# One pipelined program for the first layer's attention, with the expert weights split on GpSimd, and a scan stage that sums its states transposed

**Profile.** The page is one execution under the profiler, slowest core; times in us unless marked ns, Lnnn a source line. Parts: engine busy times, 40 slices in busy tenths (PEclk is TensorE's granted clock), DMA queues, the critical chain, the costliest instruction groups (busy, mean ns, idle before and its releaser), DMA issues. The chain is left out here.

```text
span 2190.9 us, 35893 instructions
## 1 busy us (share of the span) xinstructions
PE 1801.7 (82%) x14362; PEld 1173.0 (54%) x14362; DVE 1305.4 (60%) x1725; ACT 1015.0 (46%) x1759; POOL 732.3 (33%) x464
## 2 busy tenths in 40 slices
PE   2699689779879969889988899587888988768987
PEld 1467358457547727667766678134444444413555
DVE  4644544554364459899898996246655445434775
ACT  5445445545544545545555554224444444421433
POOL 0057046235405617567756768012210000000000
PEclk9699699779869959999999999659989788975997
DMA  5000000000000010000000000000000000000000
GB/s 218 6 1 1 6 5 1 6 6 0 6 6 1 1 58 1 1 1 1 1 1 1 1 1 1 30 1 2 1 2 1 1 1 1 2 0 1 4 10 11
DMA packets 4846, 21.93 MB, mean 10 GB/s; under 512 B 656, under 2 KB 1808, under 8 KB 3216
## 3 DMA queue, kind: packets, MB, share of 16 engines
q1 hardware_dynamic: 4688, 19.63, 2.5%
HBM read 18.58 MB, written 1.05 MB: 9 GB/s over the span
## 5 line engine op out<-in xcount | busy, mean ns | idle before, releaser
L1468 POOL TENSOR_TENSOR mb_hc<-mb_st,mb_cr 128x1024 f32<-128x1024 f32 x128 | 315.7, 2472 | 189.1 <-DVE mb_st L1558 165.3
L1558 DVE TENSOR_TENSOR_SCAN mb_st<-mb_da,psum 128x1024 f32<-128x1024 f32 x128 | 290.4, 2278 | 44.9 <-PE psum L1247 34.7
L1271 PEld LDWEIGHTS psum<-mb_hc,pack_const 128*128 128x128 f32 x2048 | 256.9, 199 | 31.0 <-issue 25.3
L1271 PE MATMUL psum<-mb_hc,pack_const 128*128 128x128 f32 x2048 | 263.5, 284 | 0.0
L1130 POOL TENSOR_TENSOR ffn_hl<-ffn_h,ffn_hh 128x512 fp32r<-128x512 f32 x128 | 164.8, 1289 | 140.3 <-ACT ffn_hh L1034 140.0
L913 POOL TENSOR_TENSOR moe_hl<-moe_h,moe_hh 128x512 fp32r<-128x512 f32 x64 | 82.6, 1316 | 338.6 <-ACT moe_hh L902 338.6
L1075 DVE SCALAR_TENSOR_TENSOR ffn_h<-psum,pack_ffn,ffn_s 128x512 f32<-128x512 f32 x128 | 95.7, 750 | 156.0 <-ACT ffn_s L1044 151.1
L1247 PE MATMUL psum<-mb_dg,mb_dut 64*128 64x256 f32 x1024 | 154.6, 422 | 28.7 <-DVE mb_st L1558 28.3
L1384 ACT ACTIVATE mb_da<-mb_dt,decay 128x512 f32<-128x512 f32 x256 | 169.4, 712 | 0.3 <-DVE mb_st L1558 0.2
L1330 ACT ACTIVATE mb_cr<-psum 128x512 f32<-128x512 f32 x128 | 76.0, 594 | 178.4 <-PE psum L1256 172.4
L1044 ACT ACTIVATE ffn_s<-psum,pack_ffn 128x512 f32<-128x512 f32 x128 | 87.9, 689 | 111.7 <-PE psum L638 111.6
(11 more groups left out here) (372 smaller groups left out, 3859.3 us busy)
## 6 DMA issues: line engine op xcount, KB each, us to landing
landed<-pack_experts_dram SPq DMA_DIRECT2D x8, 1024.0 KB, 8.1
pack_cross<-pack_cross_dram SPq DMA_DIRECT2D x1, 3086.0 KB, 10.0
pack_setup<-pack_setup_dram SPq DMA_DIRECT2D x1, 1313.0 KB, 6.8
Xin<-xT_dram SPq DMA_DIRECT2D x5, 256.0 KB, 2.7
pack_last<-pack_last_dram SPq DMA_DIRECT2D x1, 1088.5 KB, 5.2
out_dram<-tokens SPq DMA_DIRECT2D x4, 256.0 KB, 2.0
pack_mamba<-pack_mamba_dram SPq DMA_DIRECT2D x1, 894.0 KB, 8.9
pack_const<-pack_const_dram SPq DMA_DIRECT2D x1, 631.5 KB, 4.0
```

The lines of the kernel that those rows point to most:

```text
L1271: ins = matmul(k.ps[6 + t][:, p * PAIR:(p + 1) * PAIR], w["ident"], parts[:, :, t, n, :], start=False, stop=i >= 2 * SLOTS - GN and n == G ...
L1468: nc.gpsimd.tensor_tensor(four(hC[:, u % STR, :]), four(st[:, u % STR, :]), by, ALU.mult).then_inc(read, 1)
L1558: nc.vector.tensor_tensor_scan(st[:, u % STR, :][:, way], a[:, way], x[:, way], 0.0, ALU.mult, ALU.add).then_inc(ran, 1)
```

**Starting point.**

| | us |
|---|---|
| median of 3 runs (lowest, highest) | 2192.2 (2190.62, 2194.01) |
| the profiled execution, its time | 2192.7 |
| the profiled execution, its span | 2190.9 |
| PE busy in the span | 1801.7 |
| DVE busy | 1305.4 |
| ACT busy | 1015.0 |
| POOL busy | 732.3 |

**Computes.**

```python
# layer 0, attention (8 heads, 64 tokens a sequence; the weights are folded ahead into 96 wide queries and keys)
query_r = _pope((c_q @ W_qr).reshape(B_, L_, N_HEAD, D_ROPE), angles_q)   # softplus, then a rotation
key_r = _pope(kr_sel, angles_k)
scores = (einsum(q_c, k_c) + einsum(q_r, key_r)) * scale
attn = jax.nn.softmax(scores, axis=-1)
out = einsum(attn, v) ... @ W_out
# layer 0, experts (after the attention): relu experts by given gates, then a top-2 expert FFN
# layer 1, attention: a two-way selective scan, 256 channels, 16 states
x = silu(causal_conv(x)); dt = softplus(dt_proj(x_dbl) + bias)
h = exp(dt * A) * h + (dt * u) * B          # one step per token, per state
y = einsum('bdn,bn->bd', h, C) + D * u      # summed over the 16 states
out = (y * silu(z)) @ out_proj
```

**Change tried.** The first attention becomes one program for all four chunks ahead of the loop, 16 units (a pair of sequences each) in a software pipeline of 29 slots: in one slot TensorE makes the queries of the unit four ahead, the scores of the unit two ahead, the transposes of the unit one behind and the weighted sums of the unit two behind, and a quarter of the work of a later chunk's keys, latent and values. The rotation's multiplication goes to GpSimd. The experts' weights are split there as well, two pieces of 512 columns a slot. The loop keeps the two expert stages. In the scan stage the multiplied states are written in another order and summed by transposes that accumulate in PSUM, so that the sums are turned and have to be turned back; VectorE's copies from PSUM and the bias addition go to ScalarE, the product dt*u and the memset to GpSimd, some operands come from PSUM instead of SBUF, and the slots of the side work are laid out anew.

```diff
-SPLIT = 2048
-LANDINGS = 4
+PIECE = 512
+LANDINGS = 3
...
-def split_experts(k, where):
...
-            for c in range(pieces):
-                act.wait_ge(k.loaded[f"experts{c}"], 16)
-                nc.scalar.activation(piece(k.high, c), k.landed[:, c % LANDINGS, :], ACT.Copy).then_inc(high, 1)
...
-                nc.vector.tensor_tensor(piece(k.low, c), k.landed[:, c % LANDINGS, :], piece(k.high, c).bitcast(F32),
-                                        ALU.subtract).then_inc(low, 1)
...
+    def steps_in(g):
+        x, i = divmod(g + 6, NU)
+        unit = [(g + 4, "q0"), (g + 4, "q1")] if 0 <= g + 4 < UNITS else [None, None]
+        return [(x, ("key", "lat", "fold", "val")[i]) if 0 <= x < NCH else None] + unit
...
+        bank = lambda s: k.ps[(1, 5, 6)[step[s] % 3]]
+        bankA, bankT = k.ps[7], k.ps[2]
+        scores = k.ps[0][:, 0:W]
...
+            def put(s):
+                n, (x, kind) = step[s], s
+                if n >= 3:
+                    was = order[n - 3]
+                    if is_soft(was):
+                        pe.wait_ge(raised, soft_of[was] + 1)
+                    else:
+                        pe.wait_ge(copied, copy_of[was] + 1)
...
+            for u in SLOTS:
+                a, b, c = steps_in(u)
+                v, i = divmod(u - 6, NU)
+                if 0 <= u - 1 < UNITS:
+                    turn(u - 1)
+                if 0 <= v < NCH and i == 1:
+                    center(v)
+                if 0 <= v < NCH and i == 2:
+                    mean(v)
+                if a:
+                    put(a)
+                if 0 <= u + 2 < UNITS:
+                    score(u + 2)
+                if b:
+                    put(b)
+                if 0 <= u - 2 < UNITS:
+                    weigh(u - 2)
+                if c:
+                    put(c)
+                if 0 <= v < NCH and i == 0:
+                    mix_heads(v)
...
+                    act.wait_ge(bounded, n + 1)
+                    nc.scalar.activation(soft[:, n % 3, :], soft[:, n % 3, :], ACT.Exp).then_inc(expd_soft, 1)
+                    copy(dst, src[64:96, :])
+                    act.wait_ge(expd_soft, n + 1)
+                    nc.scalar.activation(soft[:, n % 3, :], soft[:, n % 3, :], ACT.Ln, bias=1.0).then_inc(logd, 1)
...
+            for u in SLOTS:
+                a, b, c = steps_in(u)
+                v, i = divmod(u - 6, NU)
+                if 0 <= u - 3 < UNITS:
+                    copy_mixed(u - 3)
+                if 0 <= u - 1 < UNITS:
+                    copy_turned(u - 1)
+                if a:
+                    get(a)
+                if 0 <= u + 1 < UNITS:
+                    exp(u + 1)
+                if 0 <= v < NCH and i == 1:
+                    square(v)
+                if 0 <= v < NCH and i == 2:
+                    root(v)
+                if b:
+                    get(b)
+                if c:
+                    get(c)
...
+                nc.gpsimd.tensor_tensor(groups(dst), groups(soft[:, n % 3, :]), table, ALU.mult).then_inc(spun, 1)
+            def split(n):
+                pool.wait_ge(landed[n % LANDINGS], 16 * (n // LANDINGS + 1))
+                nc.gpsimd.tensor_copy(piece(k.high, n), landing(n)).then_inc(high, 1)
+                pool.wait_ge(high, n + 1)
+                nc.gpsimd.tensor_tensor(piece(k.low, n), landing(n), piece(k.high, n).bitcast(F32), ALU.subtract).then_inc(low, 1)
+            done = 0
+            for u in SLOTS:
+                for s in steps_in(u):
+                    if is_soft(s):
+                        spin(s)
+                if u >= -4:
+                    for n in range(done, min(PIECES, done + 2)):
+                        split(n)
+                    done = min(PIECES, done + 2)
...
+            def lift(s):
+                n = soft_of[s]
+                dve.wait_ge(logd, n + 1)
+                tt(soft[:, n % 3, :], bank(s)[0:64, :], soft[:, n % 3, :], ALU.max).then_inc(raised, 1)
...
+            def lower(u):
+                dve.wait_ge(scored, u + 1)
+                if u >= 3:
+                    dve.wait_ge(turned, u - 2)
+                tops = top[:, u % 2, :]
+                link(nc.vector.tensor_reduce(tops, groups(scores), AX, ALU.max))
+                tt(groups(prob[:, u % 3, :]), groups(scores), spread(tops, SEQ), ALU.subtract).then_inc(lowered, 1)
+            def norm(u):
+                all_, part = groups(prob[:, u % 3, :]), whole[:, u % 2, :]
+                dve.wait_ge(expd, u + 1)
+                link(nc.vector.tensor_reduce(part, all_, AX, ALU.add))
+                link(nc.vector.reciprocal(part, part))
+                tt(all_, all_, spread(part, SEQ), ALU.mult).then_inc(weighed, 1)
...
-                parts = hC[:, u % STR, :].rearrange("p (b t n l) -> p b t n l", b=2, t=2, n=GN)
+                parts = hC[:, u % STR, :].rearrange("p (t n c) -> p t n c", t=2, n=GN)
                 for t in range(2):
                     for n in range(GN):
-                        ins = matmul(k.ps[6 + t][:, p * PAIR:(p + 1) * PAIR], w["ident"], parts[:, :, t, n, :], start=False,
-                                     stop=i >= 2 * SLOTS - GN and n == GN - 1, skip_group_check=True)
+                        ins = matmul(k.ps[6 + p // 2][:, p % 2 * 256 + t * P:p % 2 * 256 + (t + 1) * P], parts[:, t, n, :],
+                                     w["ident"], is_transpose=True, start=False, stop=i >= 2 * SLOTS - GN and n == GN - 1,
+                                     skip_group_check=True)
                 ins.then_inc(added, 1)
+            def turn_back(c, t):
+                pe.wait_ge(acc_read, 2 * c + 2)
+                take_side(f"back{t}", c)
+                for p in range(NPAIR):
+                    ins = nc.tensor.transpose(side[:, p * PAIR:(p + 1) * PAIR], yT[:, p, t * P:(t + 1) * P], w["ident"])
...
+            def cut(q):
+                act.wait_ge(put, use["xproj", q] + 1)
+                if q:
+                    act.wait_ge(put, use["rate1", q - 1] + 1)
+                copy(low[96:104, :], side[96:104, :]).then_inc(cutd, 1)
...
+                nc.scalar.activation(raw[:, t, :], side, ACT.Identity, bias=w[f"dtb{q % 2}"][:, t:t + 1]).then_inc(got, 1)
...
-                four = lambda a: a.rearrange("p (b t c) -> p b t c", b=2, t=2)
-                by = cR[:, g % CR, 2 * p:2 * p + 2].rearrange("p b n l -> p b (n l)").unsqueeze(2).to_broadcast([P, 2, 2, GN * SEQ])
-                nc.gpsimd.tensor_tensor(four(hC[:, u % STR, :]), four(st[:, u % STR, :]), by, ALU.mult).then_inc(read, 1)
+                by = cR[:, g % CR, 2 * p:2 * p + 2].unsqueeze(2).to_broadcast([P, 2, 2, GN, SEQ])
+                nc.gpsimd.tensor_tensor(hC[:, u % STR, :].rearrange("p (t n b l) -> p b t n l", t=2, n=GN, b=2),
+                                        st[:, u % STR, :].rearrange("p (b t n l) -> p b t n l", b=2, t=2, n=GN), by,
+                                        ALU.mult).then_inc(read, 1)
...
+            def drive(q, t):
+                pool.wait_ge(stepd, 2 * q + t + 1)
+                if q:
+                    pool.wait_ge(put, use["turn1", q - 1] + 1)
+                nc.gpsimd.tensor_tensor(DU[:, t, :], DT[:, q % 2, t, :], U[:, t, :], ALU.mult).then_inc(dud, 1)
+                pool.wait_ge(dud, 2 * q + t + 1)
+                nc.gpsimd.memset(DT[:, q % 2, t, (SEQ - 1 if q % 2 else 0)::SEQ], BIG).then_inc(ready, 1)
...
-            def cut(q):
+                if half == 0:
+                    dve.wait_ge(got, use[f"x{t}", c] + 1)
+                    if q:
+                        dve.wait_ge(acted, 2 * q)
+                    link(ts(dst, tap(0), cw[:, t, 0:1], None, ALU.mult))
+                    link(stt(dst, tap(1), cw[:, t, 1:2], dst, ALU.mult, ALU.add))
+                else:
+                    link(stt(dst, tap(2), cw[:, t, 2:3], dst, ALU.mult, ALU.add))
+                    stt(dst, tap(3), cw[:, t, 3:4], dst, ALU.mult, ALU.add).then_inc(conved, 1)
+            def part(q):
                 dve.wait_ge(put, use["xproj", q] + 1)
                 if q:
-                    dve.wait_ge(put, use["rate1", q - 1] + 1)
                     dve.wait_ge(splitd, q)
-                nc.vector.tensor_copy(low[:, :], side[0:104, :]).then_inc(got, 1)
...
+                link(nc.vector.tensor_copy(BC[:, q % 2, :], side[0:96, :]))
+                dve.wait_ge(cutd, q + 1)
+                tt(low[0:96, :], side[0:96, :], BC[:, q % 2, :], ALU.subtract).then_inc(got, 1)
...
-                ts(raw[:, t, :], side, w[f"dtb{q % 2}"][:, t:t + 1], None, ALU.add).then_inc(got, 1)
...
+                ts(DT[:, q % 2, t, :], side, w[f"dtb{q % 2}"][:, t:t + 1], 40.0, ALU.add, ALU.min).then_inc(bounded, 1)
...
-                link(tt(DT[:, q % 2, t, :], raw[:, t, :], DT[:, q % 2, t, :], ALU.max))
-                if q:
-                    dve.wait_ge(put, use["turn1", q - 1] + 1)
-                link(tt(DU[:, t, :], DT[:, q % 2, t, :], U[:, t, :], ALU.mult))
```

(140 more changed lines are left out.)

640 lines of the change are left out of this document (272 added, 368 removed).

**Estimate beforehand.** No engine bound the first attention, its engines waiting on each other; VectorE bound the scan stage, busy 235 of 260 us. Gains of 52 and 70 us, together 122, gave 2070 us, 2015 to 2125 with 8 in 10.

**After the run.** Run time went down by 3.5%.

| | us |
|---|---|
| kernel before, median of the 4 runs beside it | 2193.11 |
| kernel after, median of 4 runs (lowest, highest) | 2117.06 (2114.49, 2117.97) |
| ratio, 95% interval | 0.9647 (0.9631 to 0.9662) |
| the profiled execution after, its span | 2116.1 |

The account below looks back on a forecast made before the run.

Parts of the forecast that it names:

- the 52 us forecast: First attention: making its four turns and the expert splitting ahead one pipeline takes 242 us to about 190.
- 9 us a slot: First attention's pipeline: with every engine nearly full, each of 16 full slots takes an estimated 9 us.
- filling, draining and the last layernorm: First attention's pipeline: these take 45 us on top of the 16 full slots.
- the 242 of the forecast: First attention before the change: 30 us of expert splitting plus four turns of 53 us.
- the step that failed: Scan stage: VectorE loses about 9 us of a phase's 69, or 0.55 us a unit.
- the 70 forecast for the stage: Scan stage, bound by VectorE: 0.5 to 0.6 us off each of 128 units, 70 us gained.
- TensorE not the next bound: Scan stage: TensorE, busy 228 of 260 us, loses about half the state sums' 283 ns pairs, so does not bound next.
- The five-dimensional access on GpSimd: Scan stage rival: GpSimd's product with C takes 4.5 us, not 2.48; stage loses 110 us, time 2250; slower had chance 0.04.
- The turning back: Scan stage: it costs VectorE two copies a chunk, already counted in the stage's 70 us gain.

**Why the time fell in the range while the scan stage's gain did not come.**

The kernel was forecast at 2070 us, 2015 to 2125; it took 2117.06. The direction held and the range did, with a sum that was 47 us too hopeful: the attention was put too low by 15 us and the scan stage too high by 60, and small terms elsewhere make up the rest. That the time still lay in the range is in part luck: had the attention gained only the 52 us forecast, with all else as measured, the time would have been about 2132 us, outside it.

**The main cause of the outcome is the attention stage.** With the new attention and the old scan stage the kernel took 2122.55 us, against 2193.17 before: 70.6 of the 76 us. It has two parts, of 24.7 and 42.6 us in the traces; no run separates them. The experts' weights are no longer split ahead of it: the first attention matmul starts at 21.8 us instead of 46.5, and GpSimd does the splitting beside PE. And the four turns, 215 us in which PE was busy 38 of 53 us, became one pipeline of 172.5 us, in the middle of which PE is busy 29.6 of 30 us. PE's busy time as a whole hardly changed, 153 us before and 149 after: its waiting went from 62 us to 23. A higher clock is not the cause: the middle of the pipeline runs at the lower level (1.2 GHz), where eight query matmuls took 2.02 us, against 1.11 at 116 us, where the level rose.

**Attention: mechanism right, its size too small.** The forecast was a gain of 52 us, from 9 us a slot (the time in which the pipeline takes in one pair of sequences), 16 slots, and 45 us for filling, draining and the last layernorm. The slot took 9.0 us in the mean. Counted from 15 us on, where the old splitting began, the new stretch is 179 us, of which 16 slots are 143 and filling, draining and the last layernorm 36: this term was mis-sized, by 9 us. The old stretch was 247 us, 5 more than the 242 of the forecast. So the gain up to the first expert stage was 67 us. The expert loop gave another 6 us that were not forecast and whose cause stays open.

**Scan stage: the step that failed** is that the change takes "about 9 us of a phase's 69" off VectorE (a phase is 16 scans and what lies between them), read from dt*u at 2.73 us and from other slow operations between SBUF operands. It took the duration of these operations as the price of these operations. VectorE was the bound, as the forecast said (its order alone, changed in a run told below, was worth 62 us), and the operations did leave it: some 74 us of groups went (39.6 of dt*u, 14.3 of the subtraction that splits B and C, 4.5 of the upper bound put on dt, 11.7 of the bias, 3.2 between the copy and the cast that a single cast replaced, 1.0 of memsets). But 53 us came back, 21.7 in the convolution, 14.5 in a cast, 11.5 in the skip products, 5.1 in the copies for the turning back, and small terms that nearly cancel, so that VectorE's busy time fell by 21 us, its idle time rose by 11, and first to last scan took 544.8 us instead of 555.0: 10 us instead of 70.

What the runs showed in its place: an operation between SBUF operands that starts behind the start of GpSimd's product waits for that product's end. The product starts as a scan ends, unless GpSimd is still at an earlier one. So the first such operation in the gap between that scan and the next runs at 0.72 us, and the second takes 2.71, of which about 2 are the wait; where GpSimd is behind, the first waits too (1.49 us instead of 0.46). The wait belongs to the gap and not to the operation that happens to meet it: take that one away, and the next in line meets it (a cast of the same split, from 418 to 2222 ns). And the change made more such gaps, by cutting the convolution of a phase from two pieces of four steps into four pieces of two. Three runs bear this out. With the product over half of its columns (half of the sum is left out), 1.06 us shorter, the waiting steps were 0.95 us shorter, and the first steps as before. With the convolution put back into two gaps a phase the kernel took 2084.95 us. With one step of the convolution a gap, the same work in another order, it took 2055.19 us, and first to last scan 486.9 us: 68 below the kernel before, about the 70 forecast for the stage. The Trainium skill, page "SBUF — State Buffer", section "Who interferes with whom", states that a VectorE instruction with two SBUF inputs contends with a GpSimd instruction that reads SBUF, and that a cast or a product with a scalar can contend too; its "Summary: rules for kernel authors" adds that the second one to issue "fully blocks" until the first finishes. The trace agrees: 2.71 us behind a product and 0.72 ahead of it, and no slowing of scans that read one operand from PSUM (2275 ns in the mean, as before).

**TensorE not the next bound: right,** as far as the runs go, and its relief was hardly a gain. The forecast counted on about half of the sums' matmul time going, and only as a danger removed. With the sums as products again, PE busy 503 us instead of 439 and VectorE without the copies for the turning back, first to last scan took 546.2 us instead of 544.8, and the kernel 2106.32. Whether the relief counts in the better order no run shows; 503 us of PE, at the clock of 0.94 that they had, would not fit into the 486.9 us that the scans took there.

**The five-dimensional access on GpSimd,** the rival by which a product of 4.5 us would have made the time 2250 us, cost next to nothing: the product took 2493 ns instead of 2472 on the mean of the whole stage.

**The turning back** was put into the sum as two copies a chunk. It stands in the open at the end, where the last chunk's copies, transposes and additions follow each other: from the last scan to the next stage the time went from 20.8 to 26.9 us, at a granted clock of 0.62 in that stretch where it was 0.84.

**The unchanged stages behind** took 811.4 us in the profiled execution after and 806.7 before. This is not the change's doing: in the five other profiled executions the same program took 801.8 to 807.3 us, with the new scan stage ahead of it (807.1 and 807.3, with only VectorE's order changed) as with the old (807.2). What makes one execution differ from another stays open.

**What to carry to other kernels.**

Read the shortest duration of a group beside its mean: where a 0.7 us operation stood at 2.7, the difference was a wait, and removing the operation handed the wait to its neighbour. Where GpSimd works through SBUF in step with VectorE, place at most one operation between SBUF operands behind each step that starts GpSimd, and let the others read PSUM or go elsewhere; the order alone was worth 62 us here, though a single step still waits where GpSimd has fallen behind. Work moved off a bound engine should be counted at its undisturbed price, and the disturbed part tested by reordering before anything is rebuilt. And set the clock of a stretch beside the duration of one kind of matmul in it: here a 1.00 at the start of the span was no record at all.

**What the runs showed of the hardware that was not expected.**

Transposes accumulate in PSUM: the sums over the states came from 1024 of them at 305 ns each, where the products with the identity took 2048 matmuls at 284, as the profile counts them. The granted clock of the scan stretch was 0.93 of full speed before and 0.84 with the transposes, and 0.94 in the run with products again, but 0.90 with the transposes in the better order, so the transposes alone do not set it; the feeding matmuls of the scans, themselves unchanged, went from 422 to 462 ns at 0.84. GpSimd is delayed in its turn: its product took 2.36 us where nothing of VectorE's stood ahead of it and 2.76 behind a first step of 0.72 us.
